# Reordering the item lists of the engines in a two-layer state-space, attention and feed-forward kernel

## The chip, the cores and the metric

The kernel runs on one core of one Trainium2 chip. The metric is the device time of one execution in microseconds (us), as the median of several runs. One execution was also recorded by the hardware profiler; its rows are what the text reads. The engines are called PE (matrix products), DVE (vector), ACT (scalar functions), POOL (GpSimd) and SP (here only the queue that starts transfers).

## What is computed

The input x has 4 sequences of 512 tokens with 512 features; a context has 256 features per token. Four residual stages follow one another, each fed with the layer-normalised x (only a Mamba-like first stage takes the context as its main input and the normalised x as its gate):

```python
x = x + _L0_xattn_ref(ctx_1024, _layernorm(x), in_proj_w, conv_w, conv_b, x_proj_w, dt_proj_w, dt_proj_b, A_log, D)
x = x + _L0_ffn_ref(_layernorm(x), w_router, b_router, norm1_w, wv, bv, wo, norm2_w, w_gate, w_up, w_down)
x = x + _L1_xattn_ref(_layernorm(x), ctx_1024, Wq, bq, Wk, bk)
x = x + _L1_ffn_ref(_layernorm(x), w1, w3, w2)
```

- Stage 1 projects the context to 512 channels, runs a causal convolution of four taps and SiLU (u), derives delta, B and C from u, and scans along the tokens with 16 states per channel: `state = state * exp(delta * A) + (delta * u) * B`, `y = sum over states of state * C`. Then `y = (y + D * u) * silu(z)`, z being the normalised x.
- Stage 2 routes each token by a sigmoid score; a routed token gets a product with wv and wo, and a feed-forward part `silu(h2 @ w_gate) * (h2 @ w_up) @ w_down` with 1408 hidden features; the others pass.
- Stage 3 forms queries and keys of the context, softmax over their products, and multiplies the normalised x by the resulting 512 x 512 matrix of each sequence.
- Stage 4 is a feed-forward part with 1365 hidden features whose weights are rounded to three values times their mean size.

## The kernel before, in words

**Blocks.** The work is cut into 8 blocks of 256 tokens, two per sequence. A block passes through all four stages, and several blocks are under way at once: while block s runs its scan, block s−1 or s−2 runs its feed-forward parts on PE, and block s+1 its projection. Only stage 3 needs both halves of a sequence for its keys (items q, k, e, t run for odd s).

**Items.** Each engine executes a list of items, in order, and nothing else decides its order. The lists stand as text in the dictionary `ORDER` (lines 42 to 240), one per engine: PE 880 items, ACT 1047, DVE 805, POOL 440, SP 84. A word is a kind, a number and a block: `Lv0/0` is kind `Lv`, chunk 0, block 0; `S5.1/0` is scan step 5, second half of the channels, block 0. The program walks the lists:

```python
orders = {engine: [item_of(word) for word in text.split()] for engine, text in ORDER.items()}
...
for kind, n, s in orders["PE"]:
```

and each item issues its instructions, with the semaphore waits that its inputs and buffers need. An engine never looks past an item that waits.

**One scan step n of block s**, sixteen per block, passes over four engines. PE spreads one row of B and one of C over all partitions (`bc`, L569), ACT copies them from PSUM (`bc`, L803) and computes exp(delta * A) in two halves (`exp n.0` and `exp n.1`, L795), POOL multiplies (delta * u) by B (`dbu`, L1272), DVE scans each half (`S n.0`, `S n.1`, L962) and multiplies the states by C (L967), and POOL adds the result to an accumulator (`add`, L1279). Before the steps come PE's `xp` (L546), ACT's `conv` (L736) and DVE's (L975), `u` (L986), `bdt`, `dl`, `sp` (softplus), `du` (L1010); behind them DVE's gate and `head` (L1039, the sum with the residual and the start of the layer norm).

```python
dve.wait_ge(dA_ready, 2 * k + j + 1)
dve.wait_ge(dbu_ready, k + 1)
```

**A feed-forward chunk n** (F for stage 2, L for stage 4, 11 chunks each) goes PE gate and up (`Fg Fu`, L650 to L652, 12 matmuls an item; `Lg Lu`, L655 and L656, 8), ACT tanh (`Ft Lt`, L869), DVE two products (`Fv Lv`, L1113 and L1117), ACT a rounding to 16 bits (`Fh Lh`, L875), POOL the remainder (`Fl Ll`, L1285), PE down (`Fd`, L674 to L676; `Ld`, L679 and L681). Gate and up have two PSUM banks (`GU`) and the products three buffers.

**Others.** Stage 2's head: `a`, `score`, `at` (PE L593, DVE L1075), `h`, `hm`, `hmA`, `hmB`, with ACT's roots `hmR` and the layer norms' `hR cR dR` (L707) and `h` (L848). Stage 3: `q k` (PE L620, ACT L854), `e` (PE L626, DVE's maximum L1159, ACT L860), `t`, `xa` (PE L611, DVE L1146), `d` (ACT L850, DVE L1107). In block 0 and 1 the weights are prepared: `abs` (L896), `wvo` (PE L691, ACT L879), `cvt` (L890), `tern` (L1193, L1195), `ws`.

**Banks by position.** All PE results but gate, up and down share two PSUM banks. A result is a round, rounds are counted along PE's list, and round r takes bank r % 2 and waits until round r−2 has been read:

```python
if kind in ROUNDS:
    rnd[kind, n, s] = len(rnd)
...
if kind in ROUNDS and rnd[kind, n, s] >= 2:
    pe.wait_ge(misc_free[bank], rnd[kind, n, s] // 2)
```

The order of PE's list so decides the bank of each round and whose reader it waits for. The chunks of gate and up are counted along the list in the same way (`chunk`).

**Function tables.** ACT loads a table whenever the next function is not in the loaded set (roots, exp and its like, tanh and so on), so the number of loads follows from the order of ACT's list.

Of the kernel before, what the change touches and what calls it, by code (L numbers as in the profile page):

```python
# [44 lines left out]
        xp0/0 xp1/0 xp2/0 xp3/0 xp0/1 xp1/1 bdt/0 xp2/1 dl0/0 dl1/0 bc0/0 bc1/0 xp3/1 bc2/0 bc3/0 bdt/1 bc4/0 dl0/1 bc5/0  # L45
        dl1/1 ws0/0 wvo0/0 bc6/0 ws1/0 wvo1/0 wvo2/0 wvo3/0 q/1 k/1 bc7/0 wvo4/0 bc8/0 bc9/0 bc10/0 bc11/0 bc12/0 tmean/0
        bc13/0 bc14/0 bc15/0 bc0/1 bc1/1 e0/1 e1/1 t0/1 e2/1 t1/1 e3/1 t2/1 bc2/1 t3/1 y0/0 y1/0 xp0/2 xp1/2 a0/0 a1/0 bc3/1
        at0/0 score/0 bc4/1 at1/0 bc5/1 xp2/2 bc6/1 h0/0 bc7/1 h1/0 bc8/1 Fg0/0 bc9/1 Fu0/0 bc10/1 xp3/2 Fg1/0 Fu1/0 Fg2/0
# [5 lines left out]
        bc9/2 Ld8/0 Fu0/1 Ld9/0 Ld10/0 Fg1/1 Fu1/1 Fg2/1 bc10/2 Fu2/1 Fd0/1 Fg3/1 Fu3/1 Fd1/1 Fg4/1 Fd2/1 Fu4/1 Fd3/1 Fg5/1
        bc11/2 Fu5/1 bc12/2 Fg6/1 Fd4/1 bc13/2 Fu6/1 Fg7/1 bdt/3 Fu7/1 Fd5/1 Fg8/1 bc14/2 Fd6/1 Fu8/1 bc15/2 Fg9/1 Fu9/1
        Fd7/1 Fg10/1 bc0/3 Fu10/1 Fd8/1 dl0/3 Fd9/1 dl1/3 bc1/3 Fd10/1 y0/2 bc2/3 y1/2 c0/1 c1/1 q/3 xa0/1 k/3 xa1/1 e0/3
        e1/3 a0/2 a1/2 t0/3 d0/1 at0/2 d1/1 at1/2 score/2 e2/3 t1/3 Lg0/1 Lu0/1 Lg1/1 Lu1/1 bc3/3 e3/3 Lg2/1 Lu2/1 h0/2 t2/3
        Ld0/1 Lg3/1 h1/2 Lu3/1 Ld1/1 Lg4/1 t3/3 Lu4/1 bc4/3 bc5/3 xp0/4 Lg5/1 Lu5/1 Ld2/1 Lg6/1 Ld3/1 Lu6/1 xp1/4 Ld4/1
        Lg7/1 Ld5/1 Lu7/1 Lg8/1 Lu8/1 Ld6/1 Lg9/1 Lu9/1 Ld7/1 Lg10/1 Lu10/1 bc6/3 Fg0/2 bc7/3 bc8/3 Fu0/2 Ld8/1 Ld9/1 Fg1/2
        Fu1/2 bc9/3 Fg2/2 Fu2/2 Fg3/2 Fu3/2 Ld10/1 xp2/4 Fg4/2 Fd0/2 bc10/3 xp3/4 Fu4/2 bc11/3 Fd1/2 Fd2/2 Fg5/2 Fu5/2 Fg6/2  # L60
        Fu6/2 bc12/3 Fg7/2 Fd3/2 Fd4/2 Fu7/2 Fg8/2 bc13/3 Fu8/2 bc14/3 Fd5/2 Fg9/2 Fu9/2 Fg10/2 Fd6/2 bc15/3 bdt/4 Fu10/2
        Fd7/2 Fd8/2 Fd9/2 dl0/4 Fd10/2 dl1/4 xp0/5 xp1/5 y0/3 c0/2 y1/3 c1/2 bc0/4 xa0/2 xa1/2 a0/3 bc1/4 bc2/4 a1/3 bc3/4
        at0/3 d0/2 d1/2 score/3 at1/3 Lg0/2 bc4/4 Lu0/2 bc5/4 bc6/4 Lg1/2 xp2/5 Lu1/2 Lg2/2 Lu2/2 xp3/5 Lg3/2 Ld0/2 Lu3/2
        Lg4/2 Lu4/2 Ld1/2 Lg5/2 Ld2/2 Ld3/2 Lu5/2 Lg6/2 Lu6/2 Ld4/2 Lg7/2 Ld5/2 Lu7/2 Lg8/2 h0/3 Lu8/2 Ld6/2 Lg9/2 h1/3
        Lu9/2 Ld7/2 Lg10/2 Lu10/2 bc7/4 Fg0/3 Ld8/2 bc8/4 Fu0/3 Ld9/2 Ld10/2 Fg1/3 Fu1/3 Fg2/3 bc9/4 Fu2/3 Fg3/3 Fd0/3 Fu3/3
        bc10/4 bdt/5 Fg4/3 Fu4/3 Fd1/3 Fd2/3 Fg5/3 bc11/4 bc12/4 Fd3/3 Fu5/3 Fg6/3 Fd4/3 Fu6/3 Fd5/3 Fg7/3 Fu7/3 dl0/5
        bc13/4 Fg8/3 Fu8/3 bc14/4 Fg9/3 bc15/4 Fu9/3 Fd6/3 Fd7/3 Fg10/3 bc0/5 Fu10/3 Fd8/3 dl1/5 bc1/5 Fd9/3 Fd10/3 bc2/5
        y0/4 y1/4 c0/3 c1/3 xa0/3 a0/4 a1/4 xa1/3 at0/4 score/4 at1/4 q/5 bc3/5 k/5 e0/5 bc4/5 d0/3 d1/3 Lg0/3 Lu0/3 h0/4
# [5 lines left out]
        c0/4 y1/5 c1/4 bc1/6 xa0/4 bc2/6 xa1/4 a0/5 a1/5 bc3/6 at0/5 score/5 at1/5 d0/4 bc4/6 d1/4 xp2/7 Lg0/4 Lu0/4 xp3/7
        Lg1/4 Lu1/4 Lg2/4 Lu2/4 h0/5 Ld0/4 Lg3/4 Ld1/4 Lu3/4 Lg4/4 Ld2/4 h1/5 Lu4/4 bc5/6 Lg5/4 Lu5/4 bc6/6 Lg6/4 Lu6/4
        Ld3/4 bc7/6 Ld4/4 Lg7/4 Lu7/4 Lg8/4 Lu8/4 Ld5/4 bc8/6 Ld6/4 Lg9/4 Lu9/4 Lg10/4 Ld7/4 Lu10/4 bc9/6 Fg0/5 Ld8/4 Fu0/5
        Ld9/4 Fg1/5 Fu1/5 Ld10/4 Fg2/5 bc10/6 Fu2/5 Fg3/5 bc11/6 Fd0/5 Fd1/5 Fu3/5 Fg4/5 Fd2/5 Fu4/5 bc12/6 bdt/7 Fg5/5
        Fu5/5 Fg6/5 Fu6/5 Fd3/5 bc13/6 Fg7/5 bc14/6 Fu7/5 Fd4/5 Fg8/5 Fd5/5 Fu8/5 Fg9/5 bc15/6 Fu9/5 Fg10/5 Fd6/5 bc0/7
        Fd7/5 Fu10/5 Fd8/5 bc1/7 dl0/7 dl1/7 Fd9/5 Fd10/5 bc2/7 y0/6 y1/6 c0/5 c1/5 q/7 xa0/5 a0/6 a1/6 xa1/5 at0/6 score/6
        at1/6 k/7 d0/5 bc3/7 d1/5 e0/7 Lg0/5 h0/6 Lu0/5 e1/7 Lg1/5 h1/6 Lu1/5 t0/7 Lg2/5 e2/7 t1/7 Lu2/5 e3/7 Ld0/5 Ld1/5  # L80
        Lg3/5 Lu3/5 Lg4/5 t2/7 bc4/7 Lu4/5 bc5/7 Ld2/5 Lg5/5 bc6/7 Lu5/5 t3/7 Lg6/5 Lu6/5 Lg7/5 Ld3/5 Lu7/5 bc7/7 Lg8/5
        Ld4/5 Lu8/5 Lg9/5 Ld5/5 Lu9/5 Ld6/5 bc8/7 Lg10/5 Lu10/5 Fg0/6 bc9/7 Ld7/5 Ld8/5 bc10/7 Fu0/6 bc11/7 Fg1/6 Fu1/6
        Fg2/6 bc12/7 Ld9/5 Ld10/5 bc13/7 Fu2/6 Fg3/6 Fu3/6 bc14/7 Fg4/6 Fu4/6 Fd0/6 Fd1/6 Fd2/6 Fg5/6 Fu5/6 Fg6/6 bc15/7
        Fu6/6 Fd3/6 Fg7/6 Fu7/6 Fd4/6 Fg8/6 Fu8/6 Fd5/6 Fg9/6 Fd6/6 Fu9/6 y0/7 y1/7 Fg10/6 Fu10/6 Fd7/6 Fd8/6 Fd9/6 Fd10/6
        a0/7 a1/7 at0/7 c0/6 c1/6 at1/7 score/7 xa0/6 xa1/6 h0/7 h1/7 Fg0/7 Fu0/7 Fg1/7 d0/6 d1/6 Fu1/7 Fg2/7 Fd0/7 Fu2/7
        Fd1/7 Fg3/7 Fu3/7 Fg4/7 Fd2/7 Fu4/7 Fd3/7 Fg5/7 Fd4/7 Fu5/7 Fg6/7 Fu6/7 Fg7/7 Fd5/7 Fu7/7 Fg8/7 Fd6/7 Fu8/7 Fd7/7
        Fg9/7 Fu9/7 Fd8/7 Fg10/7 Fu10/7 Lg0/6 Fd9/7 Lu0/6 Fd10/7 Lg1/6 Lu1/6 Lg2/6 Lu2/6 Ld0/6 Lg3/6 Lu3/6 Ld1/6 Lg4/6 c0/7
        Lu4/6 c1/7 Lg5/6 xa0/7 Ld2/6 xa1/7 Lu5/6 Lg6/6 Lu6/6 Ld3/6 Lg7/6 Lu7/6 Ld4/6 Lg8/6 Ld5/6 Lu8/6 Ld6/6 Lg9/6 Ld7/6
# [1239 lines left out]
```

## Time and profile of the kernel before

| | |
|---|---|
| median of 3 runs | 1360.37 us (1359.25 to 1360.9) |
| the profiled execution's own time | 1359.54 us |
| its span in the profile | 1357.8 us |
| mean granted clock of PE | 0.855 |
| busy: DVE, PE, ACT, POOL | 1088.1, 991.5, 792.8, 749.6 us |
| HBM read and written | 38.98 and 4.19 MB, 32 GB/s over the span |

The span runs from the first to the last instruction; 1.7 us of the execution lie outside it. A busy time counts an engine's instructions, not its waits. The views used below are: part 1 of the page (busy time); the windows (busy time of each engine in a stretch, then in brackets the number of instructions, then PE's granted clock, the share of the transfer engines' time, GB/s); the waits (which instruction waited for which, in all, how often, the longest); and the timeline (start, duration, engine, line, operation, output <- inputs, shapes, count, and in square brackets the idle time just before on that engine and what ended it).

### The profile page before, as it was taken

Reading aid. Unit: us, or ns where it says so; the run is one execution under the profiler, and the core shown is the slowest. Engines: PE = TensorE matmul, PEld = TensorE weight load, DVE = VectorE, ACT = ScalarE, POOL = GpSimd, SP = SyncE. Lnnn points to the kernel's source line nnn. Section 1 sums busy time; section 2 is a strip of 40 time slices with the busy share of each in tenths; the row PEclk is TensorE's granted clock in tenths of the full one; section 3 lists DMA queues with packets and bytes.
Section 4 is the critical chain, followed back from the end, with each engine's and each line's share of the span. In section 5 each row is a group of like instructions: output and inputs, shape, how many; then the busy total and the mean of one; then the engine's idle time right before and its main releaser. Section 6 shows DMA issues by size and latency. Waiting matters only on the chain. (4 is left out here: it accounts for less than half of the span.)

```text
span 1357.8 us, 17549 instructions
## 1 busy us (share of the span) xinstructions
PE 991.5 (73%) x5789; PEld 654.1 (48%) x5789; DVE 1088.1 (80%) x1952; ACT 792.8 (58%) x1700; POOL 749.6 (55%) x451
## 2 busy tenths in 40 slices
...
DMA packets 20415, 44.31 MB, mean 33 GB/s; under 512 B 2090, under 2 KB 3626, under 8 KB 20324
## 3 DMA queue, kind: packets, MB, share of 16 engines
...
HBM read 38.98 MB, written 4.19 MB: 32 GB/s over the span
## 5 line engine op out<-in xcount | busy, mean ns | idle before, releaser
L1272 POOL TENSOR_TENSOR dBu<-du,bcs 128x1024 f32<-128x1024 f32 x128 | 308.3, 2414 | 193.5 <-DVE du L1010 123.8
L1279 POOL TENSOR_TENSOR acc<-acc,dBu 128x1024 f32<-128x1024 f32 x128 | 309.2, 2416 | 165.2 <-DVE dBu L967 159.0
L795 ACT ACTIVATE DA<-delta,negA 128x256 f32<-128x256 f32 x512 | 222.5, 468 | 67.8 <-DVE dBu L967 61.0
L1285 POOL TENSOR_TENSOR arena<-arena 128x256 f16<-128x256 f32 (+1 forms) x176 | 121.1, 690 | 228.7 <-ACT arena L875 228.4
L967 DVE TENSOR_TENSOR dBu<-DA,bcs 128x512 f32<-128x512 f32 x256 | 177.1, 692 | 27.4 <-DVE DA L962 0.9
L962 DVE TENSOR_TENSOR_SCAN DA<-DA,carry,dBu 128x256 f32<-128x256 f32 x256 | 178.2, 741 | 12.9 <-POOL dBu L1272 11.2
L962 DVE TENSOR_TENSOR_SCAN DA<-DA,dBu 128x256 f32<-128x256 f32 x256 | 162.9, 681 | 22.8 <-ACT DA L795 12.6
L1113 DVE SCALAR_TENSOR_TENSOR arena<-arena,GU 128x256 f32<-128x256 f32 (+1 forms) x176 | 72.8, 414 | 71.1 <-ACT arena L869 70.7
L875 ACT ACTIVATE arena<-arena 128x256 f16<-128x256 f32 (+1 forms) x176 | 72.1, 411 | 89.8 <-DVE arena L1117 88.9
L569 PE MATMUL M<-low_rows,sel 96*128 96x256 bf16 x256 | 53.9, 300 | 92.8 <-ACT bcs L803 58.5
L803 ACT ACTIVATE bcs<-M 128x512 f32<-128x512 f32 x128 | 74.8, 586 | 61.5 <-PE M L569 44.6
L650 PE MATMUL GU<-tT,wg_sb 128*128 128x256 f16 x352 | 97.3, 276 | 11.6 <-DVE arena L1117 8.9
L655 PE MATMUL GU<-arena,w1q 128*128 128x256 f16 (+1 forms) x352 | 83.5, 277 | 19.2 <-DVE arena L1117 11.0
L652 PE MATMUL GU<-tT,wg_sb 128*128 128x256 f16 x352 | 97.2, 276 | 0.0
L651 PE MATMUL GU<-tT,wg_sb 128*128 128x256 f16 x352 | 97.2, 276 | 0.0
L650 PE MATMUL GU<-tT,wu_sb 128*128 128x256 f16 x352 | 96.1, 273 | 0.0
L652 PE MATMUL GU<-tT,wu_sb 128*128 128x256 f16 x352 | 96.1, 273 | 0.0
L651 PE MATMUL GU<-tT,wu_sb 128*128 128x256 f16 x352 | 96.0, 273 | 0.0
L655 PE MATMUL GU<-arena,w3q 128*128 128x256 f16 (+1 forms) x352 | 83.9, 278 | 0.0
L656 PE MATMUL GU<-arena,w3q 128*128 128x256 f16 (+1 forms) x352 | 83.9, 278 | 0.0
L656 PE MATMUL GU<-arena,w1q 128*128 128x256 f16 (+1 forms) x352 | 83.2, 276 | 0.0
L1117 DVE SCALAR_TENSOR_TENSOR arena<-arena,GU 128x256 f32<-128x256 f32 (+1 forms) x176 | 74.0, 420 | 7.8 <-PE D L681 1.8
...
## 6 DMA issues: line engine op xcount, KB each, us to landing
...
```

The source lines that it names most:

```text
L650: nc.tensor.matmul(GU[c % 2][:, cols], hi, hh[:, d, :], start=(d == 0), stop=False)
L651: nc.tensor.matmul(GU[c % 2][:, cols], hi, hl[:, d, :], start=False, stop=False)
L652: last = nc.tensor.matmul(GU[c % 2][:, cols], lo, hh[:, d, :], start=False, stop=(d == KD - 1))
L655: nc.tensor.matmul(GU[c % 2][0:m, cols], w, dh[:, d, :], start=(d == 0), stop=False)
L656: last = nc.tensor.matmul(GU[c % 2][0:m, cols], w, dl[:, d, :], start=False, stop=(d == KD - 1))
L795: last = nc.scalar.activation(dA[j][:, i, :], delta[s % 2][:, e, :], ACT.Exp, scale=negA[:, e * DS + n:e * DS + n + 1])
L803: nc.scalar.activation(bcs[k % 3][:, :, :], M2, ACT.Copy).then_inc(misc_free[bank], 1)
L962: nc.vector.tensor_tensor_scan(dA[j][:, i, :], dA[j][:, i, :], dBu[k % 3][:, e, :], initial, ALU.mult, ALU.add).then_inc(scan_done, 1)
L967: nc.vector.tensor_tensor(dBu[k % 3][:, 2 * j:2 * j + 2, :], dA[j], c_row, ALU.mult)\
L1272: nc.gpsimd.tensor_tensor(dBu[k % 3][:, :, :], du[:, :, :], b_row, ALU.mult).then_inc(dbu_ready, 1)
L1279: nc.gpsimd.tensor_tensor(acc[:, :, :], acc[:, :, :], dBu[k % 3][:, :, :], ALU.add)\
L1285: nc.gpsimd.tensor_tensor(pl[c % 3][0:m, :], pb[c % 3][0:m, :], ph[c % 3][0:m, :], ALU.subtract)\
```

## The change

Only the text of `ORDER` changes. The lists of PE, ACT, DVE and POOL hold the same items as before in another order; the list of SP, the code, the buffers and the functions stay. Since banks are given by position, 68 of the 347 rounds get the other bank. The diff rewrites nearly every line of the four lists; here are the places that the text speaks of, the lines before and after of each.

```diff
 ORDER = {
     "PE": """
...
-        xp2/3 Lg0/0 Lu0/0 Lg1/0 Lu1/0 Lg2/0 h0/1 Lu2/0 Lg3/0 Ld0/0 Ld1/0 Lu3/0 Lg4/0 Lu4/0 Lg5/0 Ld2/0 Lu5/0 Lg6/0 Ld3/0
-        h1/1 Ld4/0 Lu6/0 Lg7/0 Lu7/0 Lg8/0 bc6/2 Ld5/0 Lu8/0 Lg9/0 bc7/2 bc8/2 Lu9/0 Ld6/0 Ld7/0 xp3/3 Lg10/0 Lu10/0 Fg0/1
...
+        Lg0/0 Lu0/0 bc5/2 Lg1/0 xp2/3 Lu1/0 Lg2/0 Ld0/0 h0/1 Lu2/0 Lg3/0 Lu3/0 Lg4/0 Lu4/0 Lg5/0 Ld1/0 bc6/2 Ld2/0 Lu5/0
+        Ld3/0 Lg6/0 h1/1 Lu6/0 Lg7/0 Lu7/0 Ld4/0 Lg8/0 Ld5/0 bc7/2 bc8/2 Lu8/0 Lg9/0 Ld6/0 Lu9/0 Lg10/0 Lu10/0 Ld7/0 xp3/3
...
     "ACT": """
-        conv0/0 conv1/0 conv2/0 conv3/0 conv0/1 u/0 conv1/1 conv2/1 acc0/0 zroot/0 bdt/0 dl0/0 bdt2/0 dl1/0 bc0/0 bc1/0 sp/0
-        conv3/1 spw/0 exp0.0/0 z/0 bc2/0 exp0.1/0 u/1 exp1.0/0 bc3/0 exp1.1/0 exp2.0/0 bdt/1 exp2.1/0 bc4/0 bdt2/1 exp3.0/0
-        exp3.1/0 dl0/1 dl1/1 bc5/0 sp/1 exp4.0/0 wvo0/0 exp4.1/0 bc6/0 spw/1 abs0/0 wvo1/0 abs1/0 cvt0/0 cvt1/0 exp5.0/0
-        abs2/0 wvo2/0 abs3/0 cvt2/0 q/1 k/1 bc7/0 abs4/0 wvo3/0 abs5/0 exp5.1/0 cvt3/0 exp6.0/0 abs6/0 cvt4/0 wvo4/0 abs7/0
-        cvt5/0 cvt6/0 cvt7/0 abs8/0 abs9/0 exp6.1/0 exp7.0/0 abs10/0 bc8/0 cvt8/0 abs11/0 bc9/0 exp7.1/0 exp8.0/0 cvt9/0
...
-        exp2.1/2 dR/0 dN/0 exp3.0/2 bc3/2 bc4/2 d0/0 exp3.1/2 d1/0 hmR/1 conv2/3 exp4.0/2 Lt0/0 bc5/2 exp4.1/2 Lt1/0 h0/1
-        Lh0/0 exp5.0/2 Lh1/0 Lt2/0 Lh2/0 Lt3/0 Lh3/0 exp5.1/2 Lt4/0 Lh4/0 Lt5/0 exp6.0/2 Lh5/0 Lt6/0 h1/1 exp6.1/2 Lh6/0
...
-        h1/7 dR/6 dN/6 Ft0/7 d0/6 Fh0/7 Ft1/7 d1/6 Fh1/7 Ft2/7 Fh2/7 Ft3/7 Fh3/7 Ft4/7 Fh4/7 Ft5/7 Fh5/7 Ft6/7 Fh6/7 Ft7/7
...
+        conv0/0 conv1/0 conv2/0 conv3/0 conv0/1 u/0 conv1/1 bdt/0 dl0/0 conv2/1 bdt2/0 dl1/0 bc0/0 sp/0 zroot/0 spw/0
+        exp0.0/0 exp0.1/0 conv3/1 bc1/0 acc0/0 bc2/0 z/0 u/1 exp1.0/0 exp1.1/0 bc3/0 bdt/1 exp2.0/0 exp2.1/0 exp3.0/0 bc4/0
+        exp3.1/0 dl0/1 dl1/1 bc5/0 bdt2/1 sp/1 exp4.0/0 wvo0/0 exp4.1/0 spw/1 abs0/0 abs1/0 cvt0/0 bc6/0 cvt1/0 abs2/0
+        exp5.0/0 abs3/0 wvo1/0 q/1 bc7/0 wvo2/0 cvt2/0 abs4/0 exp5.1/0 abs5/0 exp6.0/0 cvt3/0 k/1 abs6/0 cvt4/0 abs7/0
+        cvt5/0 cvt6/0 wvo3/0 wvo4/0 abs8/0 abs9/0 exp6.1/0 exp7.0/0 cvt7/0 abs10/0 cvt8/0 abs11/0 bc8/0 exp7.1/0 cvt9/0
...
+        exp1.1/2 a0/1 exp2.0/2 a1/1 dR/0 exp2.1/2 dN/0 bc3/2 exp3.0/2 d0/0 bc4/2 d1/0 exp3.1/2 Lt0/0 hmR/1 exp4.0/2 Lt1/0
+        Lh0/0 exp4.1/2 bc5/2 Lh1/0 h0/1 Lt2/0 exp5.0/2 Lh2/0 Lt3/0 Lt4/0 conv2/3 exp5.1/2 Lh3/0 Lh4/0 Lt5/0 exp6.0/2 Lh5/0
...
+        h1/7 dR/6 dN/6 Ft0/7 Fh0/7 Ft1/7 Fh1/7 Ft2/7 d0/6 Fh2/7 d1/6 Ft3/7 Fh3/7 Ft4/7 Ft5/7 Fh4/7 Fh5/7 Ft6/7 Fh6/7 Ft7/7
...
     "DVE": """
-        conv0/0 conv1/0 conv2/0 conv3/0 conv0/1 u/0 conv1/1 zn/0 zn2/0 bdt/0 conv2/1 bdt2/0 wmax0/0 sp1/0 conv3/1 sp2/0 du/0
-        S0.0/0 wmax1/0 gate/0 S0.1/0 u/1 S1.0/0 S1.1/0 S2.0/0 bdt/1 S2.1/0 wmax2/0 S3.0/0 ws0/0 S3.1/0 sp1/1 ws1/0 S4.0/0
-        sp2/1 cvt0/0 S4.1/0 cvt1/0 S5.0/0 cvt2/0 S5.1/0 cvt3/0 S6.0/0 cvt4/0 bdt2/1 cvt5/0 cvt6/0 S6.1/0 cvt7/0 S7.0/0
...
-        xa1/0 S1.1/2 dA/0 S2.0/2 dB/0 score/1 at0/1 gate/2 S2.1/2 at1/1 S3.0/2 hm1/1 d0/0 hmA/1 d1/0 hmB/1 S3.1/2 Lv0/0
-        S4.0/2 h0/1 Lv1/0 S4.1/2 Lv2/0 S5.0/2 Lv3/0 S5.1/2 Lv4/0 conv2/3 Lv5/0 Lv6/0 h1/1 Lv7/0 Lv8/0 S6.0/2 Lv9/0 S6.1/2
...
-        hA/4 sp2/5 hB/4 du/5 xa0/3 S0.0/5 S0.1/5 S1.0/5 xa1/3 S1.1/5 S2.0/5 at0/4 dA/3 score/4 S2.1/5 at1/4 dB/3 e0/5 S3.0/5
-        d0/3 hm1/4 hmA/4 d1/3 hmB/4 t0/5 S3.1/5 h0/4 e1/5 Lv0/3 S4.0/5 Lv1/3 h1/4 t1/5 Lv2/3 S4.1/5 e2/5 t2/5 e3/5 Lv3/3
...
-        hmB/7 xa1/6 h0/7 h1/7 dA/6 dB/6 d0/6 Fv0/7 d1/6 Fv1/7 Fv2/7 Fv3/7 Fv4/7 Fv5/7 Fv6/7 Fv7/7 Fv8/7 Fv9/7 Fv10/7 Lv0/6
...
+        conv0/0 conv1/0 conv2/0 conv3/0 conv0/1 u/0 conv1/1 bdt/0 zn/0 conv2/1 bdt2/0 sp1/0 sp2/0 zn2/0 du/0 wmax0/0 conv3/1
+        S0.0/0 gate/0 S0.1/0 u/1 S1.0/0 wmax1/0 S1.1/0 S2.0/0 bdt/1 S2.1/0 S3.0/0 S3.1/0 wmax2/0 ws0/0 sp1/1 ws1/0 sp2/1
+        cvt0/0 S4.0/0 S4.1/0 cvt1/0 cvt2/0 S5.0/0 bdt2/1 S5.1/0 cvt3/0 cvt4/0 S6.0/0 cvt5/0 cvt6/0 S6.1/0 cvt7/0 S7.0/0
...
+        xa1/0 dA/0 S1.1/2 S2.0/2 gate/2 score/1 dB/0 at0/1 S2.1/2 at1/1 d0/0 hm1/1 d1/0 hmA/1 S3.0/2 S3.1/2 hmB/1 Lv0/0
+        Lv1/0 S4.0/2 S4.1/2 Lv2/0 S5.0/2 Lv3/0 conv2/3 h0/1 S5.1/2 Lv4/0 Lv5/0 Lv6/0 Lv7/0 h1/1 Lv8/0 Lv9/0 S6.0/2 S6.1/2
...
+        hB/4 sp2/5 du/5 xa0/3 S0.0/5 S0.1/5 S1.0/5 S1.1/5 xa1/3 at0/4 S2.0/5 score/4 dA/3 S2.1/5 at1/4 dB/3 e0/5 S3.0/5
+        hm1/4 hmA/4 d0/3 d1/3 t0/5 hmB/4 S3.1/5 h0/4 Lv0/3 S4.0/5 h1/4 e1/5 Lv1/3 t1/5 Lv2/3 S4.1/5 e2/5 Lv3/3 t2/5 e3/5
...
+        hmB/7 xa1/6 h0/7 h1/7 dA/6 dB/6 Fv0/7 Fv1/7 Fv2/7 d0/6 Fv3/7 Fv4/7 Fv5/7 d1/6 Fv6/7 Fv7/7 Fv8/7 Fv9/7 Fv10/7 Lv0/6
...
     "POOL": """
...
-        dbu8/4 Fl1/3 dbu9/4 add7/4 Fl2/3 add8/4 dbu10/4 Fl3/3 add9/4 Fl4/3 dbu11/4 Fl5/3 dbu12/4 add10/4 add11/4 Fl6/3
-        dbu13/4 Fl7/3 dbu14/4 add12/4 add13/4 Fl8/3 dbu15/4 Fl9/3 add14/4 Fl10/3 add15/4 dbu0/5 dbu1/5 x1a/4 dbu2/5 add0/5
...
+        dbu8/4 Fl0/3 Fl1/3 add7/4 dbu9/4 Fl2/3 dbu10/4 add8/4 Fl3/3 add9/4 Fl4/3 dbu11/4 Fl5/3 add10/4 dbu12/4 add11/4
+        dbu13/4 add12/4 Fl6/3 dbu14/4 Fl7/3 add13/4 Fl8/3 dbu15/4 Fl9/3 Fl10/3 add14/4 add15/4 dbu0/5 x1a/4 dbu1/5 add0/5
...
```

## Rows read from the trace of the kernel before

**Rows 1.** Part 1 of the page: busy time, share of the span, instructions.
```profile
PE 991.5 (73%) x5789; PEld 654.1 (48%) x5789; DVE 1088.1 (80%) x1952; ACT 792.8 (58%) x1700; POOL 749.6 (55%) x451
```

**Rows 2.** Windows: PE, PEld, DVE, ACT, POOL busy, clock; tail, then the whole.
```profile
1204.80:1357.80 153.00, 142.64 (x955) 97.46 (x953) 62.51 (x148) 52.45 (x105) 27.03 (x38) 0.99 0.02 8
sum 1357.80, PE 991.48 PEld 654.11 DVE 1088.06 ACT 792.75 POOL 749.61; mean PE 99.15 PEld 65.41 DVE 108.81 ACT 79.28 POOL 74.96
```

**Rows 3.** Waits of DVE: us in total, times, longest.
```profile
DVE arena L1113 <- ACT arena L869: 70.7, 43, 4.6
DVE arena L1075 <- PE M L593: 23.1, 10, 4.5
DVE DA L962 <- POOL dBu L1272: 21.0, 18, 2.6
```

**Rows 4.** DVE's timeline: idle stretches, the first, one in the startup, the last.
```profile
14.78 0.48 DVE L975 SCALAR_TENSOR_TENSOR delta<-M,smalls,delta 128x256 f32<-128x256 f32 x1 [1.13 <-ACT delta L736]
...
51.34 1.28 DVE L962 TENSOR_TENSOR_SCAN DA<-DA,dBu 128x256 f32<-128x256 f32 x2 [2.59 <-POOL dBu L1272]
...
1204.76 1.68 DVE L1039 TENSOR_TENSOR a<-acc,zst 128x1024 f32<-128x1024 f32 x1 [1.81 <-POOL acc L1279]
```

**Rows 5.** DVE's timeline, block 7: a scan that waits for dBu.
```profile
1089.05 1.40 DVE L962 TENSOR_TENSOR_SCAN DA<-DA,carry,dBu 128x256 f32<-128x256 f32 x2 [2.55 <-POOL dBu L1272]
```

**Rows 6.** Timelines of PE and DVE, block 2: `xp2/3` and `Lv0/0`.
```profile
407.87 2.09 PE L546 MATMUL M<-ctx_sb,inproj 128*128 128x259 f32 x4 [2.05 <-DVE arena L1107]
...
413.90 0.42 DVE L1113 SCALAR_TENSOR_TENSOR arena<-arena,GU 128x256 f32<-128x256 f32 x1 [3.12 <-ACT arena L869]
```

**Rows 7.** Timelines of ACT and DVE, block 0: what stands ahead of `S5.1/0`.
```profile
101.60 0.19 ACT L896 ACTIVATION_READ_ACCUMULATOR w1q<-w1q 128x1 f32 x1
101.69 0.67 ACT L879 ACTIVATE wvo<-D,smalls 128x512 f32<-128x512 f32 x1
102.73 1.34 ACT L896 ACTIVATE w3q<-w3q 128x1365 f32<-128x1365 f32 x1 [0.37 <-DMA w3q<-in_w3T]
...
105.16 0.70 DVE L962 TENSOR_TENSOR_SCAN DA<-DA,dBu 128x256 f32<-128x256 f32 x1 [4.24 <-ACT DA L795]
```

**Rows 8.** Timelines of PE and DVE, block 5: `at0/4` and `e0/5`.
```profile
813.70 3.65 PE L593 MATMUL M<-wvo,tT 128*128 128x512 f32 x8
...
818.94 0.74 DVE L1075 SCALAR_TENSOR_TENSOR arena<-M,head_rs,bvo 128x512 f32<-128x512 f32 x1
...
831.43 0.69 DVE L1159 TENSOR_REDUCE negmax<-M 128x1 f32<-128x512 f32 x1 [5.14 <-PE M L626]
```

**Rows 9.** Windows: a feed-forward stretch of block 2 (columns as in rows 2).
```profile
442.00:476.00 34.00, 33.70 (x261) 25.93 (x259) 31.74 (x57) 21.83 (x58) 29.76 (x19) 1.00 0.10 32
```

**Rows 10.** ACT: one group of table loads, a window, one load on the timeline.
```profile
L707 ACT ACT_TABLE_LOAD x24 | 30.8, 1283 | 0.4
...
68.00:102.00 34.00, 26.35 (x65) 11.88 (x64) 31.62 (x42) 31.48 (x57) 19.95 (x9) 0.84 0.26 83
...
25.18 1.69 ACT L809 ACTIVATE acc<-u,halfD 128x256 f32<-128x256 f32 x4
26.89 1.28 ACT L813 ACT_TABLE_LOAD   x1
28.18 0.20 ACT L813 ACTIVATE zva<-zva 128x4 f32<-128x4 f32 x1
```

**Rows 11.** Timelines of DVE and PE in the tail: `d0/6` and `Fg2/7`.
```profile
1243.99 0.69 DVE L1107 TENSOR_TENSOR arena<-M,arena 128x512 f16<-128x512 f32 x1 [3.86 <-ACT arena L850]
...
1245.52 0.28 PE L650 MATMUL GU<-tT,wg_sb 128*128 128x256 f16 x1 [1.32 <-DVE arena L1117]
```

**Rows 12.** POOL's sums: ns min/median/max; one of them and DVE beside it.
```profile
L1279 POOL TENSOR_TENSOR acc<-acc,dBu x128: 2338/2355/3735, 63.0 to 1202.4; 128x1024 f32<-128x1024 f32 x128
...
62.98 3.27 POOL L1279 TENSOR_TENSOR acc<-acc,dBu 128x1024 f32<-128x1024 f32 x1 [7.13 <-DVE dBu L967]
...
62.82 1.22 DVE L986 SCALAR_TENSOR_TENSOR u<-tmp,delta 128x1024 f32<-128x1024 f32 x1
```

More of the change, by code:

```diff
@@ L44 @@
     "PE": """
[L45 to L48, printed above, removed]
@@ L54 @@
[L54 to L58, printed above, removed]
@@ L59 @@
[L59 to L68, printed above, removed]
@@ L74 @@
[L74 to L83, printed above, removed]
@@ L84 @@
[L84 to L88, printed above, removed]
@@ new lines @@
+        at0/0 score/0 bc4/1 at1/0 bc5/1 bc6/1 xp2/2 bc7/1 h0/0 h1/0 bc8/1 Fg0/0 bc9/1 Fu0/0 Fg1/0 xp3/2 Fu1/0 Fg2/0 Fu2/0
+        Fd0/0 Fg3/0 bc10/1 Fu3/0 bc11/1 Fg4/0 Fu4/0 bdt/2 Fd1/0 bc12/1 Fg5/0 Fu5/0 Fd2/0 Fd3/0 Fg6/0 Fu6/0 bc13/1 Fd4/0
+        bc14/1 Fg7/0 Fu7/0 Fg8/0 Fd5/0 Fu8/0 bc15/1 dl0/2 Fg9/0 Fd6/0 Fd7/0 Fu9/0 Fd8/0 Fg10/0 Fu10/0 dl1/2 Fd9/0 bc0/2
+        bc1/2 Fd10/0 bc2/2 xp0/3 c0/0 y0/1 c1/0 y1/1 xp1/3 xa0/0 xa1/0 a0/1 a1/1 score/1 at0/1 bc3/2 d0/0 at1/1 bc4/2 d1/0
+        Lg0/0 Lu0/0 bc5/2 Lg1/0 xp2/3 Lu1/0 Lg2/0 Ld0/0 h0/1 Lu2/0 Lg3/0 Lu3/0 Lg4/0 Lu4/0 Lg5/0 Ld1/0 bc6/2 Ld2/0 Lu5/0
```

282 lines of the change are left out of this document (156 added, 126 removed).

## The prediction

> **What bounds it now.** I read part 1 of the page first: VectorE (DVE) is busy 80% of the span, TensorE (PE) 73% [rows 1]. An average hides stages, so I cut the span at the eight starts of the gate with the normalised input (L1039, the DVE item `head`), each the end of one block's scan; the last starts at 1204.8. Behind that point DVE is busy 62.51 of 153.0 us and PE 142.64, at a granted clock of 0.99, the upper of its two levels (2.4 GHz): the tail belongs to PE. Ahead of it DVE is busy 1088.06 − 62.51 = 1025.55 of 1204.8 us [rows 2]. So up to `head/7` DVE sets the pace and its 179 idle us are all that an order can win, beside what PE idles in the tail (10 us).
>
> The waits of DVE name what ends this idle time: tanh of the feed-forward parts (L869), the attention output matmuls (L593), the scan's products dBu from POOL (L1272) [rows 3]. I then went along DVE's timeline: before 1204.8 it has 51 idle stretches of 1 us or more, 100.0 us together, the first and the last in [rows 4]; 31 are of 1 to 2 us (43.2), 20 longer (56.8). The other 79 us are splinters below 1 us, which I leave as they are.
>
> **The change, engine by engine.** No instruction is added or removed. An item moves with everything it issues (an `Fg` its 12 matmuls, an `exp` its two ACTIVATEs), and passes few others: at most 10 on PE, 15 on ACT, 6 on DVE, 6 on POOL. By count of pairs that change places: PE 461, ACT 856, DVE 260, POOL 135, SP none.
>
> *Idle stretches.* For each of the 51 I followed the releaser back (its own releaser, or the item ahead of it on its engine) and looked for what the new lists have moved.
>
> 17, of 31.6 us, have nothing moved ahead: at 1089.05 the scan waits 2.55 us for dBu just as before [rows 5]. Credit 0.
>
> 34, of 68.4 us, have the releaser moved forward or DVE work set in front. Three (6.65 us) lie in the startup, which I chained: four waits, 9.2 us, the last of 2.59 at 51.34 [rows 4], are replaced by some 9.5 of others, as the same DVE work stands ahead of the first scan (`S0.0/0`) and `sp1/0` waits earlier instead. Credit 0, bounds ±2.
>
> 31 remain, 61.7 us. Four show how I credited them. (i) `Lv0/0` waits 3.12 us for tanh at 413.90; its gate matmuls stood behind `xp2/3`, 2.09 us at 407.87, which had itself waited 2.05 [rows 6]. In the new lists `Lg0/0 Lu0/0` go ahead of `bc5/2` and `xp2/3`, `Lt0/0` ahead of `hmR/1`, and `d0/0 d1/0` come earlier on DVE: all 3.12 are credited. (ii) `S5.1/0` waits 4.24 us for `exp5.1/0` [rows 7]; that now goes ahead of `k/1`, `wvo3/0` and `abs5/0` on ACT: 0.67 + 0.67 + 1.34 + 0.19 = 2.87 credited (the rows give `wvo3/0`, the abs and the accumulator read behind each abs; `k/1` is taken as `wvo3/0`, which has the same size). (iii) In block 5 `at0/4` is ready when its 8 matmuls end at 813.70 + 3.65 = 817.35, but DVE starts it at 818.94, behind `S2.0/5`; the new list puts it first. What follows (`at1/4`, then q and k, then the 5.14 us wait of `e0/5`) comes 1.5 us sooner [rows 8]: 1.5 credited of 5.14. (iv) Where DVE work is set in front, its duration. In all, the lesser of a stretch and of what moved from in front comes to about **40 us**; the bounds are 0 (each wait is merely replaced) and 61.7.
>
> *What PE can't give.* In the feed-forward stretches PE runs without a break: 33.70 of 34.00 us from 442 to 476 at full clock, with DVE at 31.74 [rows 9]. A tanh asked for earlier there meets matmuls that aren't done. I strike 6 us of the credit for such stretches (bounds 0 to 12).
>
> *Give-back.* What moves forward pushes something back, and that is mostly the scan's feed. On POOL 35 of the 128 `dbu` items stand behind more work than before (84.3 us) and 22 behind less (35.2): net 49.1 us, +0.38 a step. On ACT 60 `bc` copies go later (117.6) against 48 earlier (81.9): +0.28; on PE 48 (227) against 34 (175): +0.41. Most steps have lead: of 128 first-half scans 22 start right as their dBu lands, 28 within 1 us, with a median lead of 3.6 us; the rows show 18 waits, 21.0 us [rows 3]. If only these 28 pay POOL's 0.38 it is 11 us; if they pay all three, 28 × 1.07 = 30. I take **17**: POOL is the last link, and ACT and PE sit idle near most of these steps, so it should be nearer the low end.
>
> *Function tables.* The ACT list by function set needs 65 table loads (24 of them at L707 [rows 10]) and 62 in the new order, at 1.283 us each. One of the three lies between 68 and 102, where ACT is busy 31.48 of 34 us [rows 10], beside DVE at 31.62; elsewhere ACT's idle time hides them. **−1.3** (bounds 0 and −3.85). What one costs: at 26.89 a load of 1.28 us starts where the last ACTIVATE ends (25.18 + 1.69) and the next starts at 28.18, so nothing is added around it [rows 10]. By the Trainium skill (ScalarE: Activation LUTs, "What ACT_TABLE_LOAD costs") a switch also costs a drain, 2.66 us in all; by that this term would be −2.7, or −8.0 were all three on the path. The row speaks against the drain, so the sum goes by 1.28.
>
> *Tail.* `Fg2/7` waits 1.32 us for `Fv0/7`, which stood on DVE behind `d0/6`, itself 3.86 us late [rows 11]. The new DVE and ACT lists put the first Fv and Ft items ahead of `d0/6 d1/6`: **−1.3**. The other swaps there lie beside PE, which is never short: 0 (bounds −2 and +2).
>
> *Banks and queues.* PE's misc results alternate between two banks by position, so 68 of 347 rounds change bank, and each now waits for the reader two rounds ahead in the new order. That is part of the give-back. SP's list stays; its loads wait for items that move by a microsecond or two, and the one load seen near a wait cost 0.37 us [rows 7]: 0, bounds ±0.4.
>
> **Sum.** Against the profiled execution's own 1359.5 us: −40 + 6 + 17 − 1.3 − 1.3 = −19.6, so 1339.9. That execution stands 0.8 under the median of the three runs, so **1340.7**.
>
> **Rivals.**
> *Swallowed.* The next wait stands right behind the one removed: tanh waits are 43, a scan step lies between two of them, and a stretch whose releaser comes earlier can end on another engine instead. If a third of the 40 survives, 13 − 6 − 11 + 2.6 = −1.4 and the time is 1361.8; with half it is 20 − 14.4 = 5.6 and 1354.8. The case spans 1352 to 1363. For: 17 stretches already show that nothing moved. Against: many moves go together along one chain, as in (i).
>
> *Slower, by the feed of the scan.* The lags add up along PE, ACT and POOL, 0.38 + 0.28 + 0.41 = 1.07 us a step, on every step without that much lead, and DVE, in order, stops at each. The gain without the give-back is 40 − 6 + 2.6 = 36.6, so it decides from 36.6 / 1.07 = 34 steps on. 30% of the 128 steps (38) have under 1.6 us of lead and 40% (51) under 2.5; with 45 paying, the give-back is 48 us and the time 1372. Against: ACT and POOL are busy 58% and 55% [rows 1], and later steps regain a lag. A second mechanism would push the same way: a POOL sum takes 2.355 us in the median but 3.27 at 62.98, beside a DVE instruction of two inputs at 62.82, and 3.735 at the worst [rows 12], 1.38 more. Ten more such meetings on the feed, which new neighbours could bring, are 13.8 us, and with the give-back at its upper bound (30 for 17, 13 more) they use up the 19.6: 1367. Nothing in the lists shows that they meet more often, so it has 0.03 of this rival's chance. The Trainium skill (SBUF — State Buffer, "Who interferes with whom") has DVE and GpSimd lock each other out of a shared pair of ports; the two rows agree.
>
> *More.* If little is given back (11) and all 61.7 is regained but for 12, it is 61.7 − 12 − 11 + 2.6 = 41.3 and the time 1319; the case spans 1314 to 1330.
>
> *Not what it says.* The moved items could be only those with slack; (i) to (iii) speak against it, as they stand at DVE's longest waits. I count it in "swallowed".
>
> **Chances.** Forecast (1330 to 1352) 0.46; swallowed 0.20, half of it faster; slower 0.18; more 0.16. A difference under 0.2% (2.7 us) can't be told from none here. Faster: 0.46 + 0.10 + 0.16 = 0.72; the same 0.10; slower 0.18. The range runs from 1316, inside "more", to 1366, just inside "slower", and leaves out about 0.05 and 0.12.
>
> **What the profile after should show.** DVE busy as before (1088) with about 160 us idle before `head/7`, which starts near 1186; the wait of L1113 for L869 down from 70.7 to about 45, L1075 for L593 below 23; the wait of L962 for dBu up from 21 to 30 or more; 62 table loads; a tail of about 152 us. I am wrong if the dBu or bc waits grow by over 35 us (slower), if L1113's wait stays above 60 (swallowed), or if the tail moves by more than 3 us.

## The result and the profile after

The changed kernel is faster by 0.4%: the ratio to the kernel before is 0.9961 (95% interval 0.9946 to 0.9975), medians of 18 runs each 1354.59 and 1360.97 us. A second series with the same kernel gave 0.9973 (0.995 to 0.9995). That is 4 to 5 us where 19.7 were forecast, and it lies in the rival called "swallowed" (1352 to 1363, chance 0.20).

The profiled execution took 1359.47 us, near the upper end of its 18 runs (1350.91 to 1362.57), so its span is no shorter than before. What it shows is read by stage, and set against the profiles of the experiments. First part 1 of the page, then windows of the changed kernel (block 0, blocks 1 to 7 up to the last head, the tail) and, for the first two, of the kernel before:

```profile
PE 987.5 (73%) x5789; PEld 651.6 (48%) x5789; DVE 1082.2 (80%) x1952; ACT 787.0 (58%) x1697; POOL 747.9 (55%) x451
...
53.10:219.60 166.50, 52.14 (x118) 22.04 (x119) 138.76 (x191) 102.33 (x216) 82.26 (x30) 0.58 0.24 71
219.60:1207.70 988.10, 774.97 (x4673) 519.99 (x4674) 852.51 (x1557) 609.31 (x1336) 632.60 (x370) 0.89 0.05 16
1207.70:1357.70 150.00, 141.06 (x949) 97.23 (x947) 61.54 (x146) 52.17 (x106) 26.91 (x38) 0.99 0.02 8
```
```profile
51.30:213.10 161.80, 49.90 (x123) 22.31 (x123) 147.08 (x194) 101.56 (x218) 80.88 (x31) 0.58 0.24 75
213.10:1204.80 991.70, 776.68 (x4657) 520.51 (x4658) 848.68 (x1550) 612.14 (x1335) 637.80 (x371) 0.88 0.05 16
```

The tail behind the last head is 3.0 us shorter [rows 2], blocks 1 to 7 are 3.6 us shorter, and block 0 is 4.7 us longer: DVE's idle time there went from 14.7 to 27.7 us. It is longer although DVE has 8.3 us less to do in it, in part because `tern14/0`, `tern15/0` and `du/1` now stand behind `head/0`. `head/7` starts at 1207.7, where 1186 was forecast, with 187 us of idle time on DVE ahead of it for 160. ACT has 1697 instructions for 1700: three table loads fewer, 62 for 65. The waits of DVE, for the whole span as in [rows 3]:

```profile
DVE arena L1113 <- ACT arena L869: 84.9, 55, 4.3
DVE arena L1075 <- PE M L593: 19.3, 10, 4.5
DVE DA L962 <- POOL dBu L1272: 12.5, 11, 2.5
```

Two of them moved against the forecast: the tanh waits rose, the dBu waits fell. The tanh wait stayed above 60 us, the sign that the prediction gave for "swallowed", but it was a poor gauge, since most of it lies in the tail, where DVE isn't the bound. Up to the last head alone it is, first before, then after:

```profile
DVE arena L1113 <- ACT arena L869: 15.8, 16, 3.1
```
```profile
DVE arena L1113 <- ACT arena L869: 26.7, 25, 3.0
```

### The profile page after: what moved, and what is told of

It reads as the page before. It is cut to its first block and busy times, and to the rows that moved or that the text cites. A ratio compares the mean times of both kernels' runs of the same rounds, so it can differ in the third digit from the quotient of the medians.

```text
span 1357.7 us, 17546 instructions
## 1 busy us (share of the span) xinstructions
PE 987.5 (73%) x5789; PEld 651.6 (48%) x5789; DVE 1082.2 (80%) x1952; ACT 787.0 (58%) x1697; POOL 747.9 (55%) x451
## 5 line engine op out<-in xcount | busy, mean ns | idle before, releaser
L1285 POOL TENSOR_TENSOR arena<-arena 128x256 f16<-128x256 f32 (+1 forms) x176 | 118.2, 676 | 234.3 <-ACT arena L875 234.0
L1113 DVE SCALAR_TENSOR_TENSOR arena<-arena,GU 128x256 f32<-128x256 f32 (+1 forms) x176 | 72.9, 414 | 85.1 <-ACT arena L869 84.9
L569 PEld LDWEIGHTS M<-low_rows,sel 96*128 96x128 bf16 x256 | 24.3, 105 | 126.1 <-ACT bcs L803 61.5
```

What stands on the lines that cost most here:

```text
L569: last = nc.tensor.matmul(M2[:, c, :], weights, b_stack[s % 2][:, :], start=True, stop=True)
L1285: nc.gpsimd.tensor_tensor(pl[c % 3][0:m, :], pb[c % 3][0:m, :], ph[c % 3][0:m, :], ALU.subtract)\
```

## The experiments

Two theories stood at first. P: what the order regains in the middle is lost again to PE's pace. R: the startup and block 0 take the gain back. Each list was cut by the start of its items in the profile of before, and each segment takes the old or the new order (its part of the diff shown above):

```
cut at us          0 - 66   66 - 145   145 - 213.05   213.05 - 1204.7   1204.7 - end
e1_after_again     new      new        new            new               new
e2_start           new      new        new            old               old
e3_middle          old      old        old            new               old
e4_tail            old      old        old            old               new
f1_old_start       old      old        old            new               new
f3_new_to_66       new      old        old            new               new
f4_new_from_66     old      new        new            new               new
h1_new_66_145      old      new        old            new               new
h2_new_145_213     old      old        new            new               new
```

**Where it lies.** The changed kernel again, and its three parts alone.

> The changed kernel once more, for a second profile and a second timing. In the first profile the first head starts 6.4 us later than before, the last one 2.9 us later, and the tail is 3.0 us shorter. Theory P (what the order regains in the middle is lost again to PE's pace): head/0 comes within 3 us of the 213.1 of before in this profile, head/7 some 3 us earlier than before, the tail again 150 us, 4 to 7 us faster in all. Theory R (the startup and block 0 take the gain back): head/0 late by 5 us or more again, and from head/0 to head/7 10 us or more are won.

> The new order only for the items that started before 213.05 us in the profile of before (startup and block 0), the old order behind. P: within 2 us of before (the blind prediction credited the startup with nothing). R: 5 to 8 us slower than before.

> The new order only for the items that started between 213.05 and 1204.7 us in the profile of before. P: 2 to 6 us faster than before, DVE's idle time in this stretch down by no more than 6 us. R: 10 to 20 us faster.

> The new order only for the items that started after 1204.7 us. Both theories: the tail is 150 us long for 153, 2 to 3 us faster; the blind prediction had 1.3.

Ratios, here and below to the kernel before: e1 0.9973; e2 **1.0077** (1.005 to 1.0104), 10.5 us slower; e3 **0.9918** (0.9891 to 0.9945), 11.2 us faster; e4 0.9979 (0.9962 to 0.9997), 2.9 us faster. The parts add up to −3.6 us, as e1 has it. R holds: block 0 was 168.9 us long in e1's profile and 171.8 in e2's, and `head/0` again 6.5 us late in e1. The loss is larger by its median than R's 5 to 8 us (its interval begins at 6.8), and e1's profile has 8.2 us won between the first and the last head, a little under R's 10. The tail is as both theories had it; in the changed kernel's profile PE's wait at `Fg2/7` fell from 1.32 [rows 11] to 0.23 us.

**Which part of the start.**

> The old order for items that started before 213.05 us, the new order for all behind. If the parts add up (middle -11.2 us, tail -2.9 us of the first experiments): ratio 0.990, 13 to 15 us faster than the kernel before, block 0 back to 162 us. Rival: the middle's gain is only a catching up with its own late start and the two don't add: 8 us or less.

> The changed kernel with the old order for items that started between 66 and 213.05 us: new start, old block 0, new rest. If the loss of 10 us lies in the first 66 us (gate/0 and what follows): no faster than the changed kernel. If it lies behind (ACT's list of weight preparation against the exponentials): 6 to 7 us faster than the changed kernel, and 3 to 4 us slower than f1_old_start.

> The old order up to 66 us, the new one for all behind. The counterpart: 6 to 7 us slower than f1_old_start if the loss lies behind 66 us, equal to it within 2 us if it lies ahead of it.

f1 0.9913 (0.9897 to 0.9929), f3 0.9916 (0.99 to 0.9933), f4 0.9988 (0.9974 to 1.0003). By time the first 66 us cost nothing, as the hand chain had it: the 3 to 4 us expected of them did not show, though in f3's profile `head/0` and `head/1` start 4 us later than in f1's. The new order from 66 to 213 us costs 0.75%, 10 us, by f4 against f1, where 6 to 7 were expected; with the new start ahead of it, the changed kernel against f3, it costs 6.1 us (7.8 by the second series). f1 and f3 beat both kernels, by 12 us against the kernel before. The forecast for f1 was 13 to 15 us; its interval reaches from 9.7 to 14. DVE's timeline of f4 shows the loss, with two lines of ACT ahead of the last wait:

```profile
90.02 0.69 DVE L927 SCALAR_TENSOR_TENSOR tmp<-tmp 128x512 f32<-128x512 f32 x1 [2.76 <-ACT tmp L779]
...
104.11 0.75 DVE L1248 SCALAR_TENSOR_TENSOR wd_sb<-wd_sb,wsc 128x512 f16<-128x512 f32 x1 [2.94 <-ACT wd_sb L890]
...
107.33 0.70 DVE L962 TENSOR_TENSOR_SCAN DA<-DA,dBu 128x256 f32<-128x256 f32 x1
...
169.57 2.44 DVE L1193 TENSOR_SCALAR w1q<-arena,thr 128x512 fp8e4<-128x512 f32 x1 [2.55 <-DMA arena<-in_w1T]
...
213.22 2.06 ACT L825 ACTIVATE zst<-zst,zshift,zrs 128x256 f32<-128x256 f32 x4
...
216.19 0.67 ACT L860 ACTIVATE delta<-M,negmax 128x512 f32<-128x512 f32 x1
...
216.97 0.16 DVE L1163 RECIPROCAL prec<-psums 128x1 f32<-128x1 f32 x1 [4.43 <-ACT delta L860]
```

The line at 107.33 is `S5.1/0`: its wait of 4.24 us [rows 7] is gone, as credited. But four waits of 2.5 us or more stand that the kernel before did not have: `sp2/1` (2.76), which `S4.0/0` used to cover; `cvt2/0` (2.94), for which `S5.0/0` used to run first; `tern4/0` (2.55), for its load; and `t3/1` (4.43), as ACT now runs `z/1`, 4 us long, ahead of `e3/1`.

**Undoing single moves.** f2 and g1 start from the changed kernel, g1 with f2's swap too; h3 and h4 put one move of the new order into f1.

```diff
 f2, ACT
-... acc0/0 bc2/0 z/0 u/1 ...
+... acc0/0 z/0 bc2/0 u/1 ...
 g1 besides, DVE and ACT
-... ws1/0 sp2/1 cvt0/0 S4.0/0 S4.1/0 cvt1/0 cvt2/0 S5.0/0 bdt2/1 S5.1/0 ...
+... ws1/0 S4.0/0 sp2/1 cvt0/0 S4.1/0 cvt1/0 S5.0/0 bdt2/1 cvt2/0 S5.1/0 ...
-... e2/1 z/1 exp0.0/1 e3/1 t1/1 ...
+... e2/1 e3/1 z/1 exp0.0/1 t1/1 ...
 h3, ACT
-... e2/1 exp0.0/1 t1/1 e3/1 bc2/1 exp0.1/1 t2/1 z/1 t3/1 ...
+... e2/1 z/1 exp0.0/1 e3/1 t1/1 bc2/1 exp0.1/1 t2/1 t3/1 ...
 h4, DVE
-... ws1/0 S4.0/0 sp2/1 cvt0/0 S4.1/0 ...
+... ws1/0 sp2/1 cvt0/0 S4.0/0 S4.1/0 ...
```

> The changed kernel with one swap undone on ACT: z/0 ahead of bc2/0 again (behind it, it waited until bc2/0 had run, ACT idle 5.9 us, and DVE's gate/0 waited 3.3 us for it). Theory Z (one item in front of a late one costs the first part of the loss): gate/0 waits under 1 us, 3 to 4 us faster than the changed kernel. Rival (the wait moves on to u/1 or S1.0/0): no difference to the changed kernel within 1 us.

f2 gave 0.9937 (0.9918 to 0.9955): 3.3 us faster than the changed kernel's 0.9961, 4.9 than its second series. The wait of `gate/0` is gone, as theory Z had it; the time agrees but doesn't prove it, as the interval overlaps that of the changed kernel (0.9946 to 0.9975). The DVE lines of `gate/0`, first in the changed kernel, then in f2:

```profile
58.49 1.22 DVE L1031 SCALAR_TENSOR_TENSOR zst<-tmp,zst 128x1024 f32<-128x1024 f32 x1 [3.28 <-ACT zst L825]
```
```profile
54.47 2.97 DVE L1031 SCALAR_TENSOR_TENSOR zst<-tmp,zst 128x1024 f32<-128x1024 f32 x1
```

With the old block 0 behind it (f3) the same late `z/0` costs nothing by time. That it costs something on top of the new one isn't shown: f4, which has the whole old start there, is no faster than the changed kernel.

> f2_z_first with three more swaps undone in block 0: on DVE S4.0/0 again ahead of sp2/1 (it covered the wait for spw/1, which is 2.77 us in f2_z_first), on DVE S5.0/0 and bdt2/1 ahead of cvt2/0 (which waits 2.16 us), on ACT e3/1 ahead of z/1 (4.04 us long; t3/1 on DVE waits 4.43 us behind it). Theory C (the loss of block 0 is lost cover at a few named places): these waits shrink by 6 to 8 us in all, block 0 is 158 to 161 us long, and the kernel is 5 to 7 us faster than f2_z_first, ratio near 0.989. Rival A (ACT's sum of work sets block 0, so waits only move on): block 0 stays at 164 us or more and the time within 2 us of f2_z_first.

g1 gave 0.9957 (0.9938 to 0.9975), no faster than f2, and theory C as tested fell. The waits it aimed at did shrink at two places (`sp2/1` 2.77 to none over 0.4 us, `t3/1` 4.43 to 0.84), but `cvt2/0` waits 2.83, `S5.1/0` 1.53, and what block 0 won (163.9 us for 165.3) block 1 lost (145.6 for 144.2): from the first scan to `head/1` it is 309.5 us in both. One wait has moved on to `y0/0`, which waits 4.79 us for PE, where it waited 0.44 in f2. PE's line is `t2/1`, DVE's `y0/0`:

```profile
218.91 1.11 PE L630 MATMUL M<-ident,delta 128*128 128x128 f32 x4 [8.64 <-ACT arena L863]
```
```profile
222.71 1.29 DVE L1045 SCALAR_TENSOR_TENSOR x<-M,x 128x512 f32<-128x512 f32 x2 [4.79 <-PE M L574]
```

The third swap left `z/1` ahead of `t1/1` on ACT (L863), where the old order has it behind `t2/1`; PE's `t2/1` waits for that copy, and PE's `y0/0` stands behind `t2/1`. So g1 doesn't give back all the cover of the old order. Nor is rival A shown: from 66 to 145 us ACT is busy 66 of 79 us in f4, less than the 70 in f1.

> f1_old_start with the new order between 66 and 145 us. Theory A (ACT runs without a break there, so what its list loses by waits, some 3.5 us at the last abs item, and what DVE loses at sp2/1 and the cvt items, stays lost): 3 to 6 us slower than f1_old_start. Rival: all of the loss lies behind 145 us (z/1 ahead of e3/1, tern4/0 waiting for its load): within 2 us of f1_old_start.

> f1_old_start with the new order from 145 us on. Theory A: 4 to 6 us slower than f1_old_start (t3/1 waiting 4.4 us for e3/1 behind z/1, tern4/0 2.5 us), so that the two halves add up to the 10 us by which f4_new_from_66 is slower. Rival: within 2 us, the loss lies ahead of 145 us and is only seen later.

> f1_old_start with one move on ACT alone: z/1 (4.04 us) and exp0.0/1 ahead of e3/1, as in the new order. If a single long item ahead of a short one on the way to t3/1 costs its own length less the cover: 2 to 4 us slower than f1_old_start, t3/1 waiting 2 us or more. If it is covered by what stands there on DVE or given back by the earlier gate/1: within 1.5 us.

> f1_old_start with one move on DVE alone: sp2/1 and cvt0/0 ahead of S4.0/0, as in the new order. If the cover that S4.0/0 gave to the wait for spw/1 is lost for good: sp2/1 waits about 2 us and the kernel is 2 us slower. If the later wait of S5.1/0 (4.2 us) takes the delay up: within 1 us of f1_old_start, with S5.1/0 waiting some 2 us less.

h1 0.9924 (0.9899 to 0.9949), h2 0.9918 (0.9888 to 0.9949), h3 0.9922 (0.9898 to 0.9947), h4 0.9902 (0.987 to 0.9933): by time none of the four is told from f1's 0.9913, and by their medians the two halves (1.5 and 0.7 us) don't add up to f4's 10 us. With intervals of some 4 us to either side, 3 to 6 us for a half are not excluded. In the profiles `head/1` starts at 351.7 us in f1, 357.6 in h1, 355.8 in h2, 352.8 in h3, 355.2 in h4, and 365.6 in f4 (the changed kernel's two profiles differ by 2.6 us there). So each half seems late by some 4 to 6 us at that point, but the time doesn't confirm it. In h3 `t3/1` waited 2.30 us, as expected. In h4 `S5.1/0` didn't take the delay up: it waited 5.63 us, not less, after 4.43 in f1. Which of the many moves between 66 and 213 us cost the 10 us stays open; no single one tried does.

**What the middle is paced by.** g2 and g3 leave out a third of the matmuls of gate and up in stage 2.

```diff
-nc.tensor.matmul(GU[c % 2][:, cols], hi, hl[:, d, :], start=False, stop=False)
-last = nc.tensor.matmul(GU[c % 2][:, cols], lo, hh[:, d, :], start=False, stop=(d == KD - 1))
+last = nc.tensor.matmul(GU[c % 2][:, cols], hi, hl[:, d, :], start=False, stop=(d == KD - 1))
```

> The kernel before with the third of the three matmuls of each term of gate and up in stage 2 left out (low part of the weight by high part of the input), so that PE has 704 matmuls less. It is the base for g3_light_f1. If PE paces the feed-forward stretches and the tail: 60 us faster or more (704 x 0.22 us = 155 us of PE work is gone, 19 of them in the tail); if DVE alone sets the pace ahead of the tail: 20 to 30 us faster.

> f1_old_start with the same matmuls left out. Theory P (part of what the new order wins is swallowed by PE's pace in the feed-forward stretches): the new order wins clearly more against g2_light_before than the 11.8 us that f1_old_start wins against the kernel before: 17 us or more. Rival D (the new order's gain has nothing to do with PE's pace): the difference stays at 8 to 14 us. Rival E (the gain is mostly on PE, as the order of gate, up and down): 6 us or less.

g2 0.9969 (0.9952 to 0.9986), g3 0.984 (0.9814 to 0.9865): the new order wins 17 us between the two, the number of theory P, though the intervals leave 13 to 22 and f1's own reaches to 14. Both forecasts for g2 missed: it is 4 us faster than the kernel before, not 20 to 30 and not 60. The windows speak against P. Middle and tail of f1, of g2, of g3:

```profile
212.50:1186.90 974.40, 766.93 (x4664) 515.73 (x4665) 843.19 (x1552) 607.81 (x1333) 633.37 (x371) 0.90 0.05 16
1186.90:1337.30 150.40, 141.03 (x949) 97.20 (x946) 61.97 (x146) 51.78 (x105) 26.90 (x38) 0.99 0.02 8
```
```profile
212.80:1207.20 994.40, 738.91 (x4055) 466.64 (x4056) 847.26 (x1550) 611.57 (x1335) 636.17 (x371) 0.86 0.05 16
1207.20:1353.20 146.00, 132.30 (x853) 87.28 (x851) 62.45 (x148) 52.48 (x105) 27.07 (x38) 0.99 0.02 8
```
```profile
212.70:1194.20 981.50, 733.63 (x4064) 463.84 (x4064) 844.34 (x1552) 608.22 (x1333) 633.69 (x371) 0.87 0.05 16
1194.20:1335.90 141.70, 129.86 (x845) 86.98 (x842) 61.87 (x146) 51.54 (x105) 27.28 (x38) 1.00 0.02 8
```

With some 600 matmuls less PE is busy 38 us less in the middle of g2 than before (738.91 for 776.68, at a granted clock of 0.86 for 0.88), and the middle is no shorter (994.4 for 991.7). In the new order it is 981.5. f1's 974.4 comes from an execution of 1339.10 us, 10 us under f1's median; e3, which runs the same lists up to the last head and took 1350.44 us, has 983.2. Only the tail shrinks clearly (146.0 for 153.0, 141.7 for 150.4), by less than the 19 us that were taken for it, as PE's busy time there fell by 10.3 us. The times agree: g3 is 9.9 us faster than f1, and the tail alone gives 8.7. P falls: PE paces the tail and not the middle, however full it looks between 442 and 476 us [rows 9].

> f1_old_start with POOL's list of before up to 1204.7 us, the new lists on the other engines. If the later dbu items of the new POOL list cost what the blind prediction took (11 us or more): 8 to 12 us faster than f1_old_start, and less waiting of the scan for dBu. If they cost nothing, as the scan's wait for dBu fell from 18.4 to 13.9 us in the middle: within 2 us of f1_old_start or slower.

g4 gave **1.0279** (1.0254 to 1.0304), 50 us slower than f1. The waits of DVE in the middle, first of f1, then of g4 (from the first to the last head):

```profile
DVE arena L1113 <- ACT arena L869: 26.6, 25, 3.0
DVE DA L962 <- POOL dBu L1272: 13.9, 12, 2.5
```
```profile
DVE arena L1113 <- ACT arena L869: 49.3, 33, 5.4
DVE DA L962 <- POOL dBu L1272: 33.2, 18, 6.8
```

The new POOL list isn't a price of the change but a part of it. The old POOL list under the new lists of the others is worse than all old or all new; the other lists were not tried alone.

## The prediction, step by step

- **Bound.** PE in the tail, as g2 and g3 bear out; ahead of it not PE, by the same two. That it is DVE there was not tried by itself.
- **Idle stretches in the middle, right in size.** The 43 DVE items that waited 1 us or more there (83.8 us before, summed along the timeline) wait 45.9 us in f1 and 51.5 in e3: 32 to 38 us regained, of some 37 credited there (the 40 less (ii)). Example (i) is gone (3.15 to 0.03 us, summed over the item, in f1); (iii) still stands at 5.43 us in the changed kernel's profile and at 2.65 in f1's. The count of 51 stretches leaves out two ahead of the lists' first items (4.33 and 3.67 us), so the splinters are 71 us and not 79; no term uses them.
- **Give-back, right in size, wrong in its mechanism.** The other items' waits in the middle rose from 59.2 to 85.3 us in f1 (87.4 in e3), 26 to 28 us, where 6 + 17 were taken. But it isn't the scan's feed: the dBu waits fell from 18.4 to 13.9 us, while tanh waits rose from 15.8 to 26.6. Nor is it PE's pace, the 6 us: the tanh waits in which the tanh itself had waited for PE came to 10.9 us before and to 10.2 in f1. The rise lies where the tanh came late behind other work on ACT: 4.9 us in 8 waits before, 16.4 in 16 in f1. In f1 `Lv2/1` is such a one, its tanh behind an exponential and three copies, 2.9 us after PE's last matmul for it. ACT's lines, then DVE's:

```profile
545.72 0.69 ACT L860 ACTIVATE delta<-M,negmax 128x512 f32<-128x512 f32 x1
...
546.70 0.60 ACT L848 ACTIVATE tT<-M 128x512 f16<-128x512 f32 x1 [0.20 <-PE M L530]
547.20 0.71 ACT L875 ACTIVATE arena<-arena 128x256 f16<-128x256 f32 x2
547.81 0.46 ACT L869 ACTIVATE arena<-GU,half 128x256 f32<-128x256 f32 x1
```
```profile
548.30 0.42 DVE L1113 SCALAR_TENSOR_TENSOR arena<-arena,GU 128x256 f32<-128x256 f32 x1 [2.41 <-ACT arena L869]
```

- **The middle's sum, near in part by luck.** Forecast 14 us (37 less 23), measured 11.2 by e3. In e3's profile the waits account for 4 of the 8.4 us won there; the rest is DVE's busy time, 844.4 for 848.7 us, which the prediction took as unchanged.
- **Startup, right by time.** Zero, by f3 against f1 (0.4 us).
- **Block 0: the step that failed.** The prediction credited it with 2.87 us at (ii) and 1.3 at a table load, and charged against it only its share in the scan's feed. The new order cost 10 us there (10.5 by e2, 10 by f4 against f1), and 6 to 8 in the changed kernel itself (against f3). With the 4 us credited that is 10 to 15 of the miss of 14 to 16 us. The working followed only the waits that the trace of before showed, and looked for what had moved in front of them. It priced what moves back only where it feeds the scan, and put the rest at nothing without a reason. What showed in its place are waits that have no row in the old trace, as DVE's own work hid them: `S4.0/0` ahead of `sp2/1`, `S5.0/0` ahead of `cvt2/0`, `S15.1/0` between `e3/1` and `t3/1`. That this lost cover makes up the 10 us is argued and not shown: g1, which gave part of it back, won nothing by time, h3 and h4 lost nothing that the time shows, and which moves cost the 10 us stays open.
- **Table loads, right in number, wrong in place.** 62, as counted. But none of the three lies between 68 and 102 us, where the 1.3 was credited: two loads start there in the kernel before (80.6 and 83.2 us) and two in the changed one (86.8 and 89.3). One is missing in the startup and two in block 4.
- **Tail.** Forecast 1.3, measured 2.9 (0.4 to 5.2); PE's waits there, those over 0.25 us summed along the timeline, fell from 4.7 (five) to 3.1 us (four), `Fg2/7` alone by 1.1.
- **Rivals.** "Swallowed" has the time, but not by its story: the middle kept 11 us, and another stretch lost them. "Slower, by the feed" is refuted by the dBu waits and by g4.
